# Thirty-one unread multiplications in TensorE's waits around an attention and a routing

### What is the reference?

```python
def _L1_xattn_ref(query, key, value, W, b):          # query: layernorm(x); key, value: the context
    q = jnp.einsum('bse,pe->bsp', query, W) + b
    k = jnp.einsum('bse,pe->bsp', key, W) + b
    v = jnp.einsum('bse,pe->bsp', value, W) + b
    scores = jnp.einsum('bqp,bkp->bqk', q, k) * (1.0 / jnp.sqrt(jnp.float32(k.shape[-1])))
    return jnp.einsum('bqk,bkp->bqp', jax.nn.softmax(scores, axis=-1), v)

def _L1_ffn_ref(x, router_w, w1, b1, w2, b2):        # 800 tokens, 8 experts, capacity C = 150
    logits = x_flat @ router_w.T
    probs = jax.nn.softmax(logits, axis=-1)
    chosen_e, chosen_p = jnp.argmax(probs, axis=-1), jnp.max(probs, axis=-1)
    pos = ...                                        # rank of the token among those of its expert
    kept = pos < C
    buf = jnp.zeros((E, C, D)).at[chosen_e, clip(pos)].add(x_flat * kept[:, None])
    h = jax.nn.gelu(jnp.einsum('ecd,edf->ecf', buf, w1) + b1[:, None, :], approximate=False)
    eo = jnp.einsum('ecf,efd->ecd', h, w2) + b2[:, None, :]
    return eo[chosen_e, clip(pos)] * (chosen_p * kept)[:, None]

x = x + _L0_xattn_ref(_layernorm(x), ctx, ...)
x = x + _L0_ffn_ref(_layernorm(x), ...)
x = x + _L1_xattn_ref(_layernorm(x), ctx, ctx, W, b)
x = x + _L1_ffn_ref(_layernorm(x), router_w, w1, b1, w2, b2)
```

### What does the change do?

A helper multiplies the identity by 256 columns of the constants, in float32, into a PSUM bank that nobody reads at that time; nothing waits for it. It is called six times, 31 multiplications in all: 2 and 7 in the products of the weights, 3 before the last batch's transposes in the pipeline, 4 before the ranks, 6 after them, and 9 before the first expert's rows.

```diff
+            def keep_clock(n, bank_no):
+
+                for _ in range(n):
+                    mm(bank(bank_no, 2 * P), ident, consts[:, 0:2 * P], start=True, stop=True)
+
             def products_of_weights():
...
                 last.then_inc(s.w_transposed, 1)
+                keep_clock(2, 7)
                 after(pe, s.wn_ready, 1)
...
                 last.then_inc(s.m_done, 1)
+                keep_clock(7, 7)
 
             def beat_c(t):
...
                 if e is not None:
+                    if e == NB - 1:
+                        keep_clock(3, 5)
                     after(pe, s.xn4_made, e + 1)
                     after(pe, s.xn4T_ready, e)
                     transpose_rows(0, xn4(e)).then_inc(s.xn4_transposed, 1)
...
                 beat_c(t)
 
 
+            keep_clock(4, 5)
             after(pe, s.hots_ready, 2)
             ranks(s.rank_done)
+            keep_clock(6, 5)
             after(pe, s.onehots_ready, 4)
             for n in range(NB):
                 last = mm(bank(7, 4 * NE, HALF), places1[:, n * HALF:(n + 1) * HALF], slot_hot[:, n * 4 * NE:(n + 1) * 4 * NE],
...
+            keep_clock(9, 0)
             rows_in1(0)
             for e in range(NE):
```

### Where does the old version spend its time?

How to read it: one execution, slowest core, us unless ns; L and a number is a source line. 1 busy time by engine, 2 the same in 40 slices (tenths; PEclk the granted TensorE clock), 3 DMA queues, 4 the chain that set the end, 5 groups by cost and what they waited for, 6 DMA issues and landing times.

```text
span 445.9 us, 8006 instructions
## 1 busy us (share of the span) xinstructions
PE 396.1 (89%) x2648; PEld 317.9 (71%) x2649; DVE 214.3 (48%) x574; ACT 137.6 (31%) x348; POOL 124.3 (28%) x149
## 2 busy tenths in 40 slices
PE   8798999978889999999999997489998459999991
PEld 8686888766646677667766754467886349999990
DVE  2869788868654444355444421346754402121211
ACT  1122222131113334433343335234543113234320
POOL 0336555630210001100010000676221077311131
PEclk9989999999699999999999998779999559999996
DMA  8998690008220000100010001469952015854000
GB/s 243 368 418 324 248 343 14 9 21 340 113 78 22 24 19 29 36 21 24 21 37 19 12 13 57 119 206 308 408 202 62 23 48 198 284 202 192 15 14 15
DMA packets 17685, 57.36 MB, mean 129 GB/s; under 512 B 3856, under 2 KB 9827, under 8 KB 14586
## 3 DMA queue, kind: packets, MB, share of 16 engines
q1 hardware_dynamic: 12062, 48.45, 29.8%
q0 software_dynamic: 3584, 5.59, 4.4%
q10 hardware_dynamic: 2012, 2.97, 2.0%
HBM read 52.23 MB, written 6.60 MB: 132 GB/s over the span
## 4 chain that ended last, share of the span: by engine, by line
PE 66%; DVE 16%; POOL 7%; issue 5%; ACT 3%; DMA 1%; POOLq 0%; DVEq 0%; ACTq 0%
PE psum L1371 15%; PE psum L1538 8%; PE psum L1549 7%; PE psum L1383 5%; PE psum L1384 5%; PE psum L1373 5%; POOL wres L553 4%; DVE wres L795 3%; PE psum L1186 2%; DVE work L795 2%; POOL wres L484 2%; PE psum L1394 2%; DVE kq_s L798 2%; PE psum L1325 2%; DVE kq_m L798 2%
## 5 line engine op out<-in xcount | busy, mean ns | idle before, releaser
L1371 PE MATMUL psum<-wres,xgT 128*64 x192 | 85.7, 596 | 1.7 <-DVE xgT L1028 1.4
L1373 PE MATMUL psum<-wt,xgT 128*64 128x512 f32 x192 | 85.7, 596 | 0.0
L541 POOL DMA_INDIRECT xg<-rows_of_layer,index x16 | 16.2, 1014 | 123.8 <-PE psum L1186 108.4
L1371 PEld LDWEIGHTS psum<-wres,xgT 128*64 128x64 f32 x192 | 25.0, 137 | 33.8 <-issue 32.4
L1383 PE MATMUL psum<-wres,hT 128*64 x192 | 45.8, 390 | 2.2 <-ACT hT L601 2.2
L1384 PE MATMUL psum<-wt,hT 128*64 128x256 f32 x192 | 45.8, 390 | 0.0
L795 DVE TENSOR_TENSOR h_sb<-h_sb,psum 128x256 f32<-128x256 f32 x48 | 20.2, 421 | 51.1 <-ACT h_sb L699 51.1
L785 ACT ACTIVATE wres<-psum,b 128x150 f32<-128x150 f32 x64 | 24.7, 386 | 54.4 <-PE psum L1538 47.8
L1033 DVE COPY wt<-wres 128x512 f32 x96 | 36.1, 421 | 0.7 <-issue 0.7
L1538 PE MATMUL psum<-wres 128*128 128x150 f32 x256 | 35.8, 299 | 0.8 <-DVE wres L1146 0.8
L699 ACT ACTIVATE h_sb<-psum 128x256 f32<-128x256 f32 x48 | 18.4, 383 | 57.6 <-PE psum L1373 57.6
(11 more groups left out here) (196 smaller groups left out, 694.9 us busy)
## 6 DMA issues: line engine op xcount, KB each, us to landing
wres<-in_experts SPq DMA_DIRECT2D x8, 2304.0 KB, 10.2
wres<-in_w SPq DMA_DIRECT2D x16, 1024.0 KB, 8.2
wres<-in_ctx SPq DMA_DIRECT2D x10, 361.0 KB, 5.6
results_by_slot<-y_sb SPq DMA_DIRECT2D x16, 128.0 KB, 1.7
wres<-in_ctx ACTq DMA_DIRECT2D x5, 361.0 KB, 11.0
rows_of_layer<-wres SPq DMA_DIRECT2D x8, 200.0 KB
rows_of_layer<-rows_sb SPq DMA_DIRECT2D x8, 100.0 KB
out<-wres SPq DMA_DIRECT2D x8, 100.0 KB
```

The source lines that it names most:

```text
L1371: mm(bank(j, rows=ROWS0), xgT[:, k * P:k * P + ROWS0], gu_part(off, k, j), start=k == 0, stop=k == KC - 1)
L1373: last = mm(bank(j)[ROWS0:P], xgT[:, k * P + ROWS0:(k + 1) * P], wt[j * KC + k][:, :], start=k == 0, stop=k == KC - 1)
```

### How fast was the old version?

| | before |
|---|---|
| median of 3 executions | 443.17 us (442.95 to 447.26) |
| the profiled execution | 447.83 us, span 445.9 us |
| mean granted clock of TensorE | 0.942 |
| TensorE matmul busy | 396.1 us (89%) |
| VectorE, ScalarE, GpSimd busy | 214.3, 137.6, 124.3 us |
| chain that ended last | PE 66%, DVE 16%, POOL 7%, issue 5%, ACT 3%, DMA 1% |

### What was expected?

The prediction took TensorE's clock as the only source of gain, in the routing where TensorE is on the chain. Its terms together make 4.4 us less if the clock holds, forecast 438.8 us, range 436.5 to 442.5.

### Faster or slower?

The edit saved 1.0% of the run time.

| | before | after |
|---|---|---|
| median of 15 executions each | 446.97 us (442.02 to 448.0) | 441.4 us (437.57 to 443.97) |
| ratio, with its 95% interval | | 0.9899 (0.9868 to 0.9929) |
| the profiled execution | 447.83 us, span 445.9 us | 443.97 us, span 442.0 us |
| mean granted clock of TensorE | 0.942 | 0.969 |
| TensorE matmul busy | 396.1 us | 403.8 us |

The kernel became faster by 1.0%, while TensorE multiplied 7.7 us longer. The ratio is not that of the two medians, which are 5.57 us apart: it stands for 4.5 us, and its interval for 3.2 to 5.9 us. Every ratio in this document leaves out executions more than 1.5% slower than the fastest of the same kernel.

A forecast was written before the change was run, and what follows sets the result against it.

The forecast's parts named there:

- the last transposes, logits and ranks: Routing: 2.53 us of matmuls at 0.57 of the clock would take about 1.2 us less at the full clock.
- the first expert's first product: Behind the routing: 6.08 us against 4.25 us for the next product, so 1.8 us less at the full clock.
- the token lists and the wait behind them: Routing: the token lists take 2.23 us and would take about 1.1 us less at the full clock.
- the first gathered rows: Before the first expert: they take 0.76 us and would take about 0.35 us less at the full clock.
- The price of an addition: Each added multiplication was put at 0.43 us, from 0.86 us for two products of the same shape.
- The forecast of nothing from the nine additions ahead of it: Layer 1's attention: the chain runs through GpSimd's gathers, so nine multiplications fitting into waits bring about 0 us.
- the copy between the gathered rows and the first expert: Before the first expert: it adds 0.76 us idle; if the clock falls there, some 1.8 us of gain goes.
- The way to the other side: Routing: the clock falls anyway, the last 15 additions take 0.85 us each, overrun by 2.1 and 3.1 us: 448 us.

### Why was the prediction right?

**The main cause, shown: TensorE's clock in layer 1's routing.** Before the change TensorE was granted 0.57 of its full clock in the stretch with the last transposes, logits and ranks, where it was busy for 2.53 of 7.00 us between waits for VectorE, ScalarE and the DMA; with the additions it is 1.00, and the stretch from the second last logits to the second expert's first product takes 24.84 us in place of 28.71. That is 3.87 us, and the two profiled executions differ by 3.86 us; the ratio of all executions stands for 4.5 us (3.2 to 5.9). With all 31 multiplications one column wide the clock stayed at 0.50 to 0.56 and the stretch at 28.71 us, so it is the clock and not the filled queue. The Trainium skill's page "TensorE: Matmul & The Clock Gate", section "HAM oscillation — how this bites in real kernels", tells of a kernel in which the wait for a DMA between bursts of multiplications throttles the engine, so that the next burst starts cold. The trace agrees: with only the nine additions before the first expert's rows left out, the token lists still took 1.26 us, as at the full clock, and after 4.62 us of waiting for the DMA the first expert's first product took 7.02 us, against 4.32 us with the wait filled.

**The sum.** The forecast was 4.4 us less, added up from steps at the full clock in place of the low one; in the traces it was 3.87 us. By its terms: the last transposes, logits and ranks, forecast 1.2 us, gave 0.87; the token lists and the wait behind them, 1.1, gave 0.96; the first gathered rows, 0.35, gave 0.28; the first expert's first product, 1.8, gave 1.76. The term that was mis-sized is the first one: it halved 2.53 us of matmuls. Matmuls this short did not halve: the transposes went from 0.60 to 0.39 us, the last logits from 0.81 to 0.49 and the first product of the ranks from 0.70 to 0.44. And the ranks stopped being what ends the wait behind them, which cost about 0.1 us more. The chain of the kernel before from the last choices on:

```profile
350.11 0.25 DVE choices L795
...
350.40 0.70 PE psum L1336 x2
351.10 0.44 PE psum L1337 x2
...
351.63 0.23 DVE work L795
```

And that of the kernel after:

```profile
349.52 0.23 DVE choices L795
349.75 0.15 DVE rt_cent L795
...
349.92 0.26 ACT rt_exp L777
...
350.70 0.23 DVE work L795
```

From the end of the choices to the next use of the ranks it is now 0.95 us through the softmax on VectorE and ScalarE, which had 1.27 us of ranks to hide behind. The forecast did not see that these would then be last. The price of an addition, taken from products with 100 in place of 128 columns of weights, held: 0.43 us.

**The absolute time.** 438.8 us was forecast and 441.4 measured, within the range. The forecast started from 443.17 us, the median of three executions; over fifteen the kernel before has 446.97. As a ratio, 438.8 to 443.17 is 0.990, and 0.9899 was measured. Both agreements are better than the mechanism earns, and in part luck: the traced 3.87 us taken off 446.97 us would be 443.1 us, above the range of 436.5 to 442.5, and the ratio is known to about 0.003 only. The medians differ by more than the stretch does, and executions of one kernel lie six microseconds apart; at least in the traces such differences arise ahead of the change.

**The attention.** The forecast of nothing from the nine additions ahead of it held: with the 22 of the routing alone its stretch was 24.83 us, the same, and with the nine alone the kernel measured 0.9984 of before (0.9939 to 1.003). From the weights' transposes, ahead of the nine, to the routing's stretch it is 68.97 us before and 68.92 to 69.00 us in every other kernel that was traced. The low clock there cost nothing because the beats start when GpSimd's gathers, about 1 us each, let them: the first two at 285.37 and 292.43, against 285.37 and 292.44 before.

**Whether the clock holds and the additions fit.** The forecast put six additions into the 3.0 us wait before the token lists and nine into the 4.6 us before the gathered rows. They fitted with 0.49 and 0.65 us left over. The clock held through the copy between the gathered rows and the first expert, where 0.75 us stay idle. The way to the other side, additions at half speed that overrun, exists in part: with the nine before the first expert's rows alone they started at the low clock and delayed the rows by 0.62 us, but raised the clock on the way and still gained 1.47 us in the stretch. The forecast had them slow throughout, 3.1 us late, which did not happen even without the additions ahead of them.

**The two halves are worth more together.** Without the nine before the first expert's rows the stretch gained 0.89 us, with these nine alone 1.47 us, with all 3.87. The 1.5 us between are the cost of a clock that falls on the way: 0.94 us because, without the nine, the first expert waited longer for its clock than in the kernel before (10.31 became 11.25 us up to the second expert), and 0.62 us because the nine alone started slowly. Each of these is one trace, and when the clock comes back within the first product differed by half a microsecond even between kernels with the same routing (6.08 and 6.56 us), so the 0.94 us is the less certain of the two.

### What carries over to other kernels?

Where TensorE is on the chain of waits in small steps, and the granted clock shows its low level, wide multiplications that nobody reads can buy the full clock for the steps between, and for the first long product behind them. Fill the whole series of waits: with a hole at its end 0.89 of the 3.87 us were left. Count the length of each wait against the price of a multiplication at the clock it will have (here 0.43 us at the full clock): with twelve and eighteen in place of six and nine the kernel took 1.0029 of its first time (0.9996 to 1.0062), though the routing ran at the full clock. Where another engine sets the beat, as GpSimd did in the attention, look for no gain: here the nine additions changed the way to the routing by less than 0.1 us. And where executions spread by more than the change is worth, compare traces by a stretch that begins ahead of the change's effect and ends behind it.

### What did the runs show of the hardware?

With one-column multiplications the records show PE busy for 5.36 of 7.00 us in the routing, and the clock was 0.56; with the wide ones 6.17 of 7.00 us, and 1.00. In the attention of the kernel before it was 6.21 of 7.00 us at 0.50. The busy share alone does not tell what the clock is.

The clock fell without a long wait: in the kernel before, the second last logits took 0.49 us at 344.49, as at the full clock, and after 1.35 us of waiting, the longest in the five microseconds before, the transposes took 0.60 us, as at the low one. With the attention's additions alone they took 0.39 us after the same wait, and it was the next logits that took 0.81 us.

Where the clock comes back within the first expert's first product does not follow from the wait ahead of it: after the same wait for the rows (4.61 or 4.62 us) that product took 6.08 us in the kernel before, 6.56 us with the attention's additions alone, which has the same routing, and 7.02 us without the nine before the first expert's rows. The Trainium skill's "TensorE: Matmul & The Clock Gate", section "What's actually happening", says that the window in which activity is judged is free-running and does not reset when a kernel starts, so that the number of multiplications at the low clock varies from run to run. These three numbers agree with that, though they come from three kernels, one trace each, and no run here shows the window itself.
